# Mixture-of-experts stage of a two-layer transformer kernel: the weighting of each group moves from GpSimd into VectorE's product, all low parts of split weights move to VectorE, and ScalarE's copies move up

## The chip, the cores and the metric

The kernel runs on the eight cores of one Trainium2 chip, each core on its own 128 rows of the input, with the same program and the same weights and nothing exchanged between them. The time of a run is that of the slowest core, in microseconds (us). Each core has TensorE (PE, matmuls, with its weight loads as PEld), VectorE (DVE), ScalarE (ACT), GpSimd (POOL) and SyncE (SP), which here only issues DMAs. The engines meet only through semaphores.

## The reference

For each row block x (128 x 256) the reference computes

```
x = x + cross_attention0(layernorm(x), ctx)      # 16 query heads, 4 key heads
x = x + moe(layernorm(x))                        # the stage of this change
x = x + cross_attention1(layernorm(x), ctx)      # int8 fake quantisation around it
x = x + bit_linear_ffn(layernorm(x))             # ternary weights

def moe(x):                                      # 32 experts, 8 chosen, hidden 96
    combine = weights of the experts kept for each row, 0 for the others    # 128 x 32
    for e in experts:
        g, u = split(x @ w_gu[e].T)              # 96 columns each
        out += (silu(g) * u) @ w_d[e].T * combine[:, e]
```

All inputs and outputs are float32. Every expert is computed for every row, and the combine weights do the choosing.

## The kernel before, in words

The 32 experts are taken in 8 groups (g = 0 to 7) of four, so a group has 4 x 96 = 384 hidden columns. One group passes through this chain:

- TensorE `gate_up(g)` (L490): x times the gate and the up weights, into two PSUM banks; three pairs of banks take turns.
- ScalarE `silus(g)` (L1149): silu of the gate bank, into `silu`.
- VectorE `gate_times_up(g)` (L883): silu times the up bank, into `gu`, one instruction of 384 columns.
- GpSimd `weigh(g)` (L1329): `gu` times the four combine weights of the group, spread over 96 columns each, into `h0`, one instruction.
- TensorE `turn_hidden(g)` (L523): three transposes of `h0` into PSUM.
- ScalarE `keep_hidden(g)` (L1155) copies them back to SBUF.
- TensorE `down(g)` (L536): times the down weights, added into one PSUM bank for all groups.

Two forms of matmul are used. Groups 0 to 3 have `gate_up` in float32 as it stands (L519). For groups 4 to 7 both factors are split into a high part, which ScalarE makes by a copy into the type fp32r (`high_gate_up`, L1164, two halves of 768 columns a group), and a low part, float32 minus the high part; three products, high x high, high x low and low x high, are added (L511 to L513). `down` is split so in groups 1, 3, 4, 5 and 6 (L553 to L555): ScalarE copies the high part of the weights (`high_down`, L1171), someone subtracts for the low part (`low_down`), and VectorE also makes the low part of the turned hidden values (`low_hidden`, L908). Who subtracts: of each gate-and-up half pair, GpSimd makes the first (L1338) and VectorE the second (L897); of the down weights VectorE makes four and GpSimd that of group 5 (L1344). `gate_up(g)` of a split group waits for both low halves before its first matmul.

TensorE's order is written out (L558 to L569): three `gate_up` ahead, then `turn_hidden(g)`, `gate_up(g + 3)`, `down(g)` for g = 0 to 4, with `turn_hidden(5)` before `down(4)`, and then `turn_hidden(g + 1)`, `down(g)` for 5 to 7. The orders of VectorE (L913 to L939), ScalarE (L1183 to L1215) and GpSimd (L1350 to L1369) are written out too; each engine runs its list strictly in order, and an instruction that waits holds all behind it. The lists also carry work for the last layer: VectorE clips and rounds two 128 x 2048 weight arrays (`clipped_wf`, `ternary_wf`), ScalarE scales them (`raw_wf`), GpSimd fills `v1b`, which the second attention reads (L1351, L1369). When the last `down` is in, VectorE begins the layer norm of the second attention (L942), and everything after is one chain.

The weights of the groups (`wm`, 1152 KB each) are loaded by SyncE in the order of the groups (L313), issued long before.

Of the kernel before, what the change touches and what calls it, by code (L numbers as in the profile page):

```python
# [55 lines left out]
POOL_DOWN = 5  # L56
VECTOR_DOWN = tuple(g for g in SPLIT_DOWN if g != POOL_DOWN)
# [20 lines left out]
logits r_max ex comb x_hi x_lo wgu_hi wgu_lo0 wgu_lo1 wdn_hi wdn_lo wdn_lo_pool  # L78
gate_up silu gu weighed h_turned h_hi h_split h_kept down
# [11 lines left out]
def build(nc, io, out):  # L91
    with ExitStack() as ctx:
# [122 lines left out]
        gu = sb("gu", [P, 3, GW])  # L215
        h0 = sb("h0", [P, 2, GW])
# [105 lines left out]
        def _(pe):  # L322
# [167 lines left out]
            def gate_up(g):  # L490
# [9 lines left out]
                if g >= 3:  # L500
                    pe.wait_ge(s["gu"], g - 2)
# [21 lines left out]
            def turn_hidden(g):  # L523
                pe.wait_ge(s["weighed"], g + 1)
                if g == 0:
                    pe.wait_ge(s["r_max"], 1)
                    pe.wait_ge(s["ex"], 1)
                if g == LEAD:
                    pe.wait_ge(s["gu"], LEAD + 2)
# [4 lines left out]
                turn(turned_bank(g), h0[:, g % 2], GT, "h_turned")  # L534

            def down(g):  # L536
# [7 lines left out]
                else:  # L544
                    if g == POOL_DOWN:
                        pe.wait_ge(s["wdn_lo_pool"], 1)
                    else:
                        pe.wait_ge(s["wdn_lo"], VECTOR_DOWN.index(g) + 1)
# [132 lines left out]
        def _(dve):  # L681
# [165 lines left out]
            def low_x():  # L847
# [31 lines left out]
            nc.vector.scalar_tensor_tensor(comb[:, :], sel[:, :], tinv[:, 1:2], r_prob[:, 0:NE], ALU.mult, ALU.mult  # L879
                                           ).then_inc(s["comb"], 1)  # L880
# [16 lines left out]
            def low_gate_up(g):  # L897
                dve.wait_ge(s["wgu_hi"], 2 * (g - LEAD) + 2)
                at = slice(WGU // 2, WGU)
                nc.vector.tensor_tensor(wgl[:, g % 2, at], wm[:, g, at], wgh[:, g % 2, at].bitcast(F32), ALU.subtract  # L900
                                        ).then_inc(s["wgu_lo1"], 1)
# [36 lines left out]

# [110 lines left out]
        def _(act):  # L1049
# [99 lines left out]
            def silus(g):  # L1149
                act.wait_ge(s["gate_up"], g + 1)  # L1150
                if g >= 2:
                    act.wait_ge(s["gu"], g - 1)
# [119 lines left out]
        def _(pool):  # L1272
# [56 lines left out]
            def weigh(g):  # L1329
                pool.wait_ge(s["gu"], g + 1)  # L1330
                if g == 0:
                    pool.wait_ge(s["comb"], 1)
                if g >= 2:
                    pool.wait_ge(s["h_turned"], g - 1)
                nc.gpsimd.tensor_tensor(by_head(h0[:, g % 2, :], EG), by_head(gu[:, g % 3, :], EG),  # L1335
                                        spread(comb[:, g * EG:(g + 1) * EG], INTER), ALU.mult).then_inc(s["weighed"], 1)

            def low_gate_up(g):  # L1338
                pool.wait_ge(s["wgu_hi"], 2 * (g - LEAD) + 1)
                at = slice(0, WGU // 2)  # L1340
                nc.gpsimd.tensor_tensor(wgl[:, g % 2, at], wm[:, g, at], wgh[:, g % 2, at].bitcast(F32), ALU.subtract  # L1341
                                        ).then_inc(s["wgu_lo0"], 1)

            def low_down(g):  # L1344
                pool.wait_ge(s["wdn_hi"], SPLIT_DOWN.index(g) + 1)
                high, low = down_place(g)
                nc.gpsimd.tensor_tensor(low, wm[:, g, WGU:], high.bitcast(F32), ALU.subtract).then_inc(s["wdn_lo_pool"], 1)
# [95 lines left out]
```

## Time and profile before

| | us |
|---|---|
| three runs | 125.52, 114.95, 115.85 |
| median of them | 115.85 |
| profiled execution, its own time | 113.98 |
| its span on the slowest core (core 3) | 112.2 |
| spans of all cores | 110.3 to 112.2 |
| busy of that span: PE / DVE / ACT / POOL | 101.1 / 69.3 / 66.1 / 44.3 |

The time of the profiled execution is the span of its slowest core and 1.8 us around it. Times in the rows below count from the start of the span of core 3. The groups' stage runs there from 43.4 us, where the first `gate_up` starts, to 78.8, where VectorE starts on its result. PE's busy time covers pipelined matmuls whose ends are modelled, so that of two neighbouring rows the difference of the starts tells what the first one costs; the idle time in brackets and the engine that ended it tell where PE stood still.

### The profile page before, as it was taken

Reading aid. Unit: us, or ns where it says so; the run is one execution under the profiler, and the core shown is the slowest. Engines: PE = TensorE matmul, PEld = TensorE weight load, DVE = VectorE, ACT = ScalarE, POOL = GpSimd, SP = SyncE. Lnnn points to the kernel's source line nnn. Section 1 sums busy time; section 2 is a strip of 40 time slices with the busy share of each in tenths; the row PEclk is TensorE's granted clock in tenths of the full one; section 3 lists DMA queues with packets and bytes.
Section 4 is the critical chain, followed back from the end, with each engine's and each line's share of the span. In section 5 each row is a group of like instructions: output and inputs, shape, how many; then the busy total and the mean of one; then the engine's idle time right before and its main releaser. Section 6 shows DMA issues by size and latency. Waiting matters only on the chain.

```text
span 112.2 us, 1853 instructions; the slowest of 8 cores (110.3 to 112.2 us)
## 1 busy us (share of the span) xinstructions
PE 101.1 (90%) x646; PEld 84.8 (76%) x646; DVE 69.3 (62%) x179; ACT 66.1 (59%) x133; POOL 44.3 (39%) x49
## 2 busy tenths in 40 slices
PE   6959999999999999999949977999978999898990
PEld 6836999968857887556649966998956999684980
DVE  2212733948977253899854698485846648395971
ACT  2212224587848918997663977278739962664650
POOL 2030330376433001058996959971340035060400
PEclk9999999999999999999999999999999995799999
DMA  1989999999999999999999980000000000000001
GB/s 4 245 261 321 323 285 299 358 319 362 332 349 331 332 331 358 345 335 348 335 340 310 301 267 8 0 0 0 0 3 6 0 0 0 6 0 3 0 0 47
DMA packets 4331, 20.94 MB, mean 187 GB/s; under 512 B 737, under 2 KB 1249, under 8 KB 2786
## 3 DMA queue, kind: packets, MB, share of 16 engines
q1 hardware_dynamic: 4176, 20.69, 56.3%
q10 hardware_dynamic: 146, 0.13, 0.4%
q8 instruction: 5, 0.08, 0.3%
q14 instruction: 4, 0.03, 0.1%
HBM read 20.69 MB, written 0.13 MB: 186 GB/s over the span
## 4 chain that ended last, share of the span: by engine, by line
PE 58%; DVE 12%; ACT 10%; POOL 8%; issue 6%; DMA 4%; ACTq 0%; DVEq 0%; POOLq 0%
PE psum L356 6%; PE psum L331 6%; PE psum L410 6%; PE psum L325 5%; POOL wgl L1341 4%; PE psum L403 4%; DMA x<-in_x 4%; PE psum L387 3%; PE psum L613 3%; PE psum L376 3%; POOL h L1335 3%; PE psum L601 2%; ACT wf L1181 2%; PE psum L511 2%; PE psum L363 2%
## 5 line engine op out<-in xcount | busy, mean ns | idle before, releaser
L331 PE MATMUL psum<-ones 128*128 128x128 f32 x138 | 20.0, 305 | 1.1 <-DVE ones L726 1.1
L331 PEld LDWEIGHTS psum<-ones 128*128 128x128 f32 x138 | 19.0, 218 | 2.0 <-DVE ones L726 1.1
L1335 POOL TENSOR_TENSOR h<-gu,comb 128x384 f32<-128x384 f32 x8 | 10.3, 1296 | 9.7 <-DVE gu L887 8.8
L519 PE MATMUL psum<-wm,xn_t 128*128 128x384 f32 x32 | 10.7, 489 | 0.0
L1341 POOL TENSOR_TENSOR wgl<-wm,wgh 128x768 fp32r<-128x768 f32 x4 | 9.4, 2360 | 0.0
L519 PEld LDWEIGHTS psum<-wm,xn_t 128*128 128x128 f32 x32 | 5.9, 190 | 3.7
L511 PE MATMUL psum<-wgh,xh 128*128 128x384 f32 x16 | 5.7, 355 | 3.3 <-POOL wgl L1341 2.7
L1153 ACT ACTIVATE silu<-psum,rstd 128x384 f32<-128x384 f32 x8 | 4.6, 580 | 5.9 <-PE psum L513 5.2
L1080 ACT ACTIVATE prob<-sc,nmax 128x128 f32<-128x128 f32 x16 | 6.2, 390 | 3.2 <-DVE nmax L774 3.2
L356 PEld LDWEIGHTS psum<-xn_t,wq 128*128 128x128 f32 x64 | 7.5, 192 | 0.5 <-issue 0.5
L1299 POOL TENSOR_TENSOR q_norm<-q_eps,neg_half 128x4 f32<-128x4 f32 x4 | 4.0, 1008 | 9.5 <-DVE q_eps L756 9.5
L356 PE MATMUL psum<-xn_t,wq 128*128 128x128 f32 x64 | 7.7, 276 | 0.0
L410 PE MATMUL psum<-wo,o_t 128*128 128x256 f32 x32 | 7.6, 380 | 0.0
L900 DVE TENSOR_TENSOR wgl<-wm,wgh 128x768 fp32r<-128x768 f32 x4 | 5.5, 1370 | 2.4 <-ACT wgh L1169 2.4
L768 DVE SCALAR_TENSOR_TENSOR sc<-psum,q_norm,mask 128x128 f32<-128x128 f32 x16 | 4.5, 343 | 4.0 <-PE psum L387 4.0
L887 DVE TENSOR_TENSOR gu<-silu,psum 128x384 f32<-128x384 f32 x8 | 4.4, 547 | 4.0 <-ACT silu L1153 3.9
L410 PEld LDWEIGHTS psum<-wo,o_t 128*128 128x128 f32 x32 | 5.8, 190 | 1.1 <-issue 0.5
L1169 ACT ACTIVATE wgh<-wm 128x768 fp32r<-128x768 f32 x8 | 6.3, 840 | 0.0
L1283 POOL TENSOR_TENSOR rstd<-vpe,neg_half 128x1 f32<-128x1 f32 x4 | 2.2, 551 | 9.7 <-DVE vpe L840 5.5
L1181 ACT ACTIVATE wf<-wf,ginv 128x2048 f32<-128x2048 f32 x3 | 6.0, 1997 | 0.0
L511 PEld LDWEIGHTS psum<-wgh,xh 128*128 128x128 f32 x16 | 3.0, 188 | 4.0 <-issue 4.0
L1385 POOL TENSOR_TENSOR gate_b<-bias,gate_b 1x1024 fp32r<-1x1024 f32 x1 | 2.4, 2380 | 8.6 <-ACT gate_b L1239 8.6
(240 smaller groups left out, 250.8 us busy)
## 6 DMA issues: line engine op xcount, KB each, us to landing
wm<-in_wm SPq DMA_DIRECT2D x8, 1152.0 KB, 28.4
wq<-in_wq SPq DMA_DIRECT2D x4, 512.0 KB, 8.7
wo<-in_wo SPq DMA_DIRECT2D x4, 512.0 KB, 13.7
bias<-in_bias SPq DMA_DIRECT2D x1, 1408.0 KB, 37.6
wf<-in_gate_w SPq DMA_DIRECT2D x1, 1024.0 KB, 18.8
wf<-in_val_w SPq DMA_DIRECT2D x1, 1024.0 KB, 20.9
wf<-in_out_w SPq DMA_DIRECT2D x1, 1024.0 KB, 36.3
wkv<-in_wk SPq DMA_DIRECT2D x1, 512.0 KB, 6.4
```

The costliest lines, as they stand in the source:

```text
L325: last = nc.tensor.transpose(to[:, c * P:(c + 1) * P], src[:, c * P:(c + 1) * P], ident[:, :])
L331: nc.tensor.matmul(to[:, 0:P], ones[:, :], ones[:, :], start=True, stop=True)
L356: last = nc.tensor.matmul(q_bank[g % 2][:, r * S:(r + 1) * S], wq[:, g, c, r * HD0:(r + 1) * HD0], xn_t[:, 0, c, :], start=c == 0, stop=c ...
L410: last = nc.tensor.matmul(bank[ACC][:, 0:D], o_t[:, g % 2, r * S:(r + 1) * S], wo[:, h, :], start=h == 0, stop=h == NH0 - 1)
L511: nc.tensor.matmul(to, xh[:, c, :], high, start=c == 0, stop=False)
L519: last = nc.tensor.matmul(gu_bank[g % 3][half][:, 0:GW], xn_t[:, 1, c, :], wm[:, g, at:at + GW], start=c == 0, stop=c == KC - 1)
L900: nc.vector.tensor_tensor(wgl[:, g % 2, at], wm[:, g, at], wgh[:, g % 2, at].bitcast(F32), ALU.subtract).then_inc(s["wgu_lo1"], 1)
L1080: last = nc.scalar.activation(prob[:, g % 2, r * S:(r + 1) * S], sc[:, g % 2, r * S:(r + 1) * S], ACT.Exp, bias=nmax[:, h:h + 1], accum_ou ...
L1169: nc.scalar.activation(wgh[:, g % 2, at], wm[:, g, at], ACT.Copy).then_inc(s["wgu_hi"], 1)
L1181: nc.scalar.activation(wf[:, j, :], wf[:, j, :], ACT.Copy, bias=RND, scale=ginv[:, j:j + 1]).then_inc(s["wf_raw"], 1)
L1335: nc.gpsimd.tensor_tensor(by_head(h0[:, g % 2, :], EG), by_head(gu[:, g % 3, :], EG), spread(comb[:, g * EG:(g + 1) * EG], INTER), ALU.mul ...
L1341: nc.gpsimd.tensor_tensor(wgl[:, g % 2, at], wm[:, g, at], wgh[:, g % 2, at].bitcast(F32), ALU.subtract).then_inc(s["wgu_lo0"], 1)
```

## The change

- `weigh` and `gate_times_up` become one VectorE function, `weighed_gate_times_up(g)`: four scalar_tensor_tensor instructions of 96 columns, (up x combine weight of the expert) x silu, straight into `h0`. The tile `gu` and its semaphore go; who waited for `gu` waits for `weighed`. `h0` has three buffers instead of two, and the function waits for `h_turned` of three groups before.
- GpSimd's `low_gate_up` and `low_down` go. VectorE's `low_gate_up` takes a half at a time, and makes both halves of groups 4 to 7; `low_down(5)` is VectorE's.
- `gate_up(g)` of a split group waits for the low part of each half ahead of that half's matmuls.
- In ScalarE's list the copies of the high parts stand sooner: group 4's before `silus(2)`, group 5's before `silus(3)`, group 6's and 7's ahead of `keep_hidden(2)` and `keep_hidden(3)`.
- In VectorE's list `clipped_wf(0)`, `ternary_wf(0)`, `clipped_wf(1)` stand later.
- GpSimd has left only the two memsets, behind waits for `gate_up` of group 0 and for the last `weighed`, and the addition into `v1b` after them.

```diff
-                    pe.wait_ge(s["wgu_lo0"], g - LEAD + 1)
-                    pe.wait_ge(s["wgu_lo1"], g - LEAD + 1)
                     for half in range(2):
+                        pe.wait_ge(s["wgu_lo"], 2 * (g - LEAD) + half + 1)
                         for c in range(KC):
...
-            def gate_times_up(g):
+            def weighed_gate_times_up(g):
                 dve.wait_ge(s["silu"], g + 1)
                 if g >= 3:
-                    dve.wait_ge(s["weighed"], g - 2)
-                nc.vector.tensor_tensor(gu[:, g % 3, :], silu[:, g % 2, :], gu_bank[g % 3][1][:, 0:GW], ALU.mult).then_inc(s["gu"], 1)
+                    dve.wait_ge(s["h_turned"], g - 2)
+                for e in range(EG):
+                    at = slice(e * INTER, (e + 1) * INTER)
+                    last = nc.vector.scalar_tensor_tensor(h0[:, g % 3, at], gu_bank[g % 3][1][:, at], comb[:, g * EG + e:g * EG + e + 1],
+                                                          silu[:, g % 2, at], ALU.mult, ALU.mult)
+                last.then_inc(s["weighed"], 1)
...
-            gate_times_up(0)
+            weighed_gate_times_up(0)
             low_x()
+            weighed_gate_times_up(1)
+            low_gate_up(LEAD, 0)
+            low_gate_up(LEAD, 1)
+            weighed_gate_times_up(2)
+            low_down(1)
+            low_gate_up(LEAD + 1, 0)
+            weighed_gate_times_up(3)
+            low_hidden(1)
+            low_gate_up(LEAD + 1, 1)
+            weighed_gate_times_up(4)
             clipped_wf(0)
-            gate_times_up(1)
-            ternary_wf(0)
-            gate_times_up(2)
-            low_down(1)
-            low_gate_up(LEAD)
-            gate_times_up(3)
-            low_hidden(1)
-            low_gate_up(LEAD + 1)
-            gate_times_up(4)
-            clipped_wf(1)
-            low_gate_up(LEAD + 2)
-            gate_times_up(5)
+            low_gate_up(LEAD + 2, 0)
+            low_gate_up(LEAD + 2, 1)
+            weighed_gate_times_up(5)
             low_down(3)
             low_hidden(3)
-            low_gate_up(LEAD + 3)
-            gate_times_up(6)
+            low_gate_up(LEAD + 3, 0)
+            low_gate_up(LEAD + 3, 1)
+            weighed_gate_times_up(6)
             low_down(4)
             low_hidden(4)
-            gate_times_up(7)
+            ternary_wf(0)
+            low_down(5)
+            weighed_gate_times_up(7)
             low_hidden(5)
             low_down(6)
             low_hidden(6)
-
+            clipped_wf(1)
             ternary_wf(1)
...
             silus(1)
+            high_gate_up(LEAD, 0)
+            high_gate_up(LEAD, 1)
             silus(2)
             keep_hidden(0)
             high_down(1)
-            high_gate_up(LEAD, 0)
-            high_gate_up(LEAD, 1)
+            high_gate_up(LEAD + 1, 0)
+            high_gate_up(LEAD + 1, 1)
             silus(3)
             keep_hidden(1)
-            high_gate_up(LEAD + 1, 0)
-            high_gate_up(LEAD + 1, 1)
             silus(4)
-            keep_hidden(2)
             high_gate_up(LEAD + 2, 0)
             high_gate_up(LEAD + 2, 1)
+            keep_hidden(2)
             silus(5)
             high_down(3)
-            keep_hidden(3)
             high_gate_up(LEAD + 3, 0)
             high_gate_up(LEAD + 3, 1)
+            keep_hidden(3)
...
-            weigh(0)
+            pool.wait_ge(s["gate_up"], 1)
             nc.gpsimd.memset(v1b[:, :, HD1:VW], 1.0)
-            weigh(1)
-            weigh(2)
-            low_gate_up(LEAD)
-            weigh(3)
-            low_gate_up(LEAD + 1)
-            weigh(4)
-            low_gate_up(LEAD + 2)
-            weigh(5)
-            low_gate_up(LEAD + 3)
-            weigh(6)
-            low_down(POOL_DOWN)
-            weigh(7)
-
+            pool.wait_ge(s["weighed"], NG)
             nc.gpsimd.memset(units[:, :], 0.0).then_inc(s["units_zeroed"], 1)
```

## Rows read from the trace of the kernel before

**Rows 1.** Cores: span, and mean granted TensorE clock.

```profile
core 1: 111.4 us, clock 0.999
core 3: 112.2 us, clock 0.985
```

**Rows 2.** The page's granted clock in 40 slices of 2.8 us, in tenths.

```profile
PEclk9999999999999999999999999999999995799999
```

**Rows 3.** Waits, 43 to 80 us: who waited for whom, total, times, longest.

```profile
PE psum L511 <- POOL wgl L1341: 2.7, 2, 1.7
```

**Rows 4.** TensorE in order of time: start, us, operation, idle before and releaser.

```profile
55.38 0.49 PE L325 MATMUL psum<-ident,h 128*128 128x128 f32 x3
57.61 0.41 PE L511 MATMUL psum<-wgh,xh 128*128 128x384 f32 x1 [1.74 <-POOL wgl L1341]
...
59.79 0.28 PE L553 MATMUL psum<-wdh,hh 128*128 128x256 f32 x1
61.11 0.42 PE L511 MATMUL psum<-wgh,xh 128*128 128x384 f32 x1
...
63.28 1.46 PE L542 MATMUL psum<-wm,h_t 128*128 128x256 f32 x6
64.57 0.49 PE L325 MATMUL psum<-ident,h 128*128 128x128 f32 x3
65.73 0.41 PE L511 MATMUL psum<-wgh,xh 128*128 128x384 f32 x1 [0.66 <-DVE wgl L900]
...
70.37 0.41 PE L511 MATMUL psum<-wgh,xh 128*128 128x384 f32 x1 [0.93 <-POOL wgl L1341]
...
77.33 1.46 PE L542 MATMUL psum<-wm,h_t 128*128 128x256 f32 x6
```

**Rows 5.** VectorE in order of time, scalar_tensor_tensor in the attention and at the end.

```profile
18.86 1.12 DVE L768 SCALAR_TENSOR_TENSOR sc<-psum,q_norm,mask 128x128 f32<-128x128 f32 x4 [1.74 <-PE psum L387]
19.91 0.15 DVE L756 TENSOR_SCALAR q_eps<-psum 128x4 f32<-128x4 f32 x1
...
109.60 0.48 DVE L1046 SCALAR_TENSOR_TENSOR y<-psum,unit,x3b 128x256 f32<-128x256 f32 x1 [0.52 <-PE psum L676]
```

**Rows 6.** VectorE in order of time, in the groups' stage.

```profile
61.08 1.22 DVE L891 TENSOR_SCALAR wf<-wf 128x2048 f32<-128x2048 f32 x1
63.39 2.19 DVE L900 TENSOR_TENSOR wgl<-wm,wgh 128x768 fp32r<-128x768 f32 x1 [1.09 <-ACT wgh L1169]
...
65.97 0.94 DVE L906 TENSOR_TENSOR wdl<-wm,wdh 128x768 fp32r<-128x768 f32 x1
66.84 0.54 DVE L910 TENSOR_TENSOR hl<-psum,hh 128x384 fp32r<-128x384 f32 x1
67.31 1.11 DVE L900 TENSOR_TENSOR wgl<-wm,wgh 128x768 fp32r<-128x768 f32 x1
```

**Rows 7.** GpSimd in order of time.

```profile
62.94 1.82 POOL L1341 TENSOR_TENSOR wgl<-wm,wgh 128x768 fp32r<-128x768 f32 x1
...
73.98 0.83 POOL L1335 TENSOR_TENSOR h<-gu,comb 128x384 f32<-128x384 f32 x1 [0.56 <-DVE gu L887]
...
74.89 1.33 POOL L1369 TENSOR_TENSOR v1b<-v,bias 128x256 f32<-128x256 f32 x1
```

**Rows 8.** ScalarE in order of time.

```profile
50.19 0.57 ACT L1153 ACTIVATE silu<-psum,rstd 128x384 f32<-128x384 f32 x1
...
52.96 1.57 ACT L1169 ACTIVATE wgh<-wm 128x768 fp32r<-128x768 f32 x2
54.43 0.58 ACT L1153 ACTIVATE silu<-psum,rstd 128x384 f32<-128x384 f32 x1
55.91 0.49 ACT L1162 ACTIVATE hh<-psum 128x384 fp32r<-128x384 f32 x1 [0.90 <-PE psum L325]
```

**Rows 9.** Loads of the group weights: issues, first and last start, times to landing.

```profile
L314 SPq DMA_DIRECT2D wm<-in_wm x8: 586/1191/5768, 13.7 to 22.5; - x8
...
DMA to landing us min/median/max: 22.8/28.4/38.0
```

More of the change, by code:

```diff
@@ L54 @@
 WHOLE_DOWN = tuple(g for g in range(NG) if g not in SPLIT_DOWN)
-POOL_DOWN = 5
-VECTOR_DOWN = tuple(g for g in SPLIT_DOWN if g != POOL_DOWN)
 WARM_START, WARM_KEYS, WARM_QUERY, WARM_MAXIMA, WARM_NORM, WARM_PROBS, WARM_LAST, WARM_OUT, WARM_HIDDEN = 11, 1, 12, 6, 15, 2, 1, 6, 15
@@ L77 @@
 q_made q_kept q_sq ssq q_eps q_norm scores scores_read maxima exps sums_inverted probs p_turned p_kept pv o_kept y0 x1_added
-logits r_max ex comb x_hi x_lo wgu_hi wgu_lo0 wgu_lo1 wdn_hi wdn_lo wdn_lo_pool
-gate_up silu gu weighed h_turned h_hi h_split h_kept down
+logits r_max ex x_hi x_lo wgu_hi wgu_lo wdn_hi wdn_lo
+gate_up silu weighed h_turned h_hi h_split h_kept down
 k1_made k1_kept v1_made v1_kept v1_ready pair_mask keys1
@@ L214, in build @@
         silu = sb("silu", [P, 2, GW])
-        gu = sb("gu", [P, 3, GW])
-        h0 = sb("h0", [P, 2, GW])
+        h0 = sb("h0", [P, 3, GW])
         h0_t = sb("h0_t", [P, 2, GW])
@@ L500, in gate_up @@
                 if g >= 3:
-                    pe.wait_ge(s["gu"], g - 2)
+                    pe.wait_ge(s["weighed"], g - 2)
                 if g >= LEAD:
                     pe.wait_ge(s["x_lo"], 1)
-                    pe.wait_ge(s["wgu_lo0"], g - LEAD + 1)
-                    pe.wait_ge(s["wgu_lo1"], g - LEAD + 1)
                     for half in range(2):
+                        pe.wait_ge(s["wgu_lo"], 2 * (g - LEAD) + half + 1)
                         for c in range(KC):
@@ L528, in turn_hidden @@
                 if g == LEAD:
-                    pe.wait_ge(s["gu"], LEAD + 2)
+                    pe.wait_ge(s["weighed"], LEAD + 2)
                 if 1 <= g < LEAD:
@@ L533, in turn_hidden @@
                     wait_kept(pe, g - 2)
-                turn(turned_bank(g), h0[:, g % 2], GT, "h_turned")
+                turn(turned_bank(g), h0[:, g % 3], GT, "h_turned")
             def down(g):
@@ L544, in down @@
                 else:
[L545 to L548, printed above, removed]
+                    pe.wait_ge(s["wdn_lo"], SPLIT_DOWN.index(g) + 1)
                     place = down_place(g)
@@ L878, in _ @@
             chained(nc.vector.tensor_tensor(sel[:, :], rest[:, 0:NE], r_prob[:, 0:NE], ALU.not_equal))
[L879 to L883 removed]
+            chained(nc.vector.scalar_tensor_tensor(comb[:, :], sel[:, :], tinv[:, 1:2], r_prob[:, 0:NE], ALU.mult, ALU.mult))
+            def weighed_gate_times_up(g):
                 dve.wait_ge(s["silu"], g + 1)
                 if g >= 3:
[L886 to L887 removed]
+                    dve.wait_ge(s["h_turned"], g - 2)
[4 more added lines that the diff above has]
+                last.then_inc(s["weighed"], 1)
             def clipped_wf(j):
@@ L895, in ternary_wf, with low_gate_up @@
                 nc.vector.tensor_scalar(w_ffn[:, j, :], wf[:, j, :], RND, None, ALU.subtract).then_inc(s["wf_ready"], 1)
-            def low_gate_up(g):
-                dve.wait_ge(s["wgu_hi"], 2 * (g - LEAD) + 2)
-                at = slice(WGU // 2, WGU)
+            def low_gate_up(g, half):
+                dve.wait_ge(s["wgu_hi"], 2 * (g - LEAD) + half + 1)
+                at = slice(half * WGU // 2, (half + 1) * WGU // 2)
                 nc.vector.tensor_tensor(wgl[:, g % 2, at], wm[:, g, at], wgh[:, g % 2, at].bitcast(F32), ALU.subtract
-                                        ).then_inc(s["wgu_lo1"], 1)
+                                        ).then_inc(s["wgu_lo"], 1)
             def low_down(g):
@@ L1151, in silus @@
                 if g >= 2:
-                    act.wait_ge(s["gu"], g - 1)
+                    act.wait_ge(s["weighed"], g - 1)
                 nc.scalar.activation(silu[:, g % 2, :], gu_bank[g % 3][0][:, 0:GW], ACT.Silu, scale=rstd[:, 1:2]).then_inc(s["silu"], 1)
@@ L1327, in _ @@
             inverse_std(2)
[L1329 to L1347, printed above, removed]
-            weigh(0)
-            nc.gpsimd.memset(v1b[:, :, HD1:VW], 1.0)
-            weigh(1)
-            weigh(2)
-            low_gate_up(LEAD)
-            weigh(3)
-            low_gate_up(LEAD + 1)
-            weigh(4)
-            low_gate_up(LEAD + 2)
-            weigh(5)
-            low_gate_up(LEAD + 3)
-            weigh(6)
-            low_down(POOL_DOWN)
-            weigh(7)
+            pool.wait_ge(s["gate_up"], 1)
+            nc.gpsimd.memset(v1b[:, :, HD1:VW], 1.0)
+            pool.wait_ge(s["weighed"], NG)
             nc.gpsimd.memset(units[:, :], 0.0).then_inc(s["units_zeroed"], 1)
```

## The prediction, written before the changed kernel was run

> **What bounds the kernel now.** I read the spans of the cores first. Core 3 is the slowest, 112.2 us against 111.4 for core 1 [rows 1]; the granted clock shows why: on core 3 it falls from full speed, 2.4 GHz, towards half in two slices near 90 us, long after the stage of this change [rows 2]. In the groups' stage it is full.
>
> Then the waits of that stage, and TensorE in order of time. TensorE is nearly always at work; it stands still for more than 0.5 us three times: 1.74 us ahead of gate_up(4) and 0.93 ahead of gate_up(7) for a low half of GpSimd, 0.66 ahead of gate_up(6) for one of VectorE [rows 3, 4]. Even the last is GpSimd's doing: that subtraction took 2.19 us where one of its size takes 0.94 [rows 6], and GpSimd was at its own from 62.94 to 64.76 [rows 7]; 64.76 plus some 0.8 is where VectorE's ended, 65.58. A GpSimd subtraction of 768 columns takes 1.82 us at best [rows 7], twice VectorE's. So GpSimd sets the pace from 55.6 to 70.4, and the three waits, 3.3 us, are what can be won there. The stage ends when down(7), started at 77.33, is through after 1.46: 78.8 [rows 4].
>
> **The change, part by part.** What VectorE gains in work decides, so its prices come first. They are differences of starts, which is what a queue costs.
>
> - A subtraction of 768: 65.97 to 66.84, 0.87, result after 0.94. A product or subtraction of 384: 66.84 to 67.31, 0.47, result after 0.55 [rows 6]. A clip of 2048: 1.22 [rows 6], which I take for the rounding too.
> - The four instructions of 96 columns. Four of 128 columns with a PSUM source, an SBUF source and a per-row scalar, as here, go from 18.86 to 19.91: 0.262 each. 256 columns take 0.48 against some 0.34 for 128 (1.12 less three times 0.262), 1.1 ns a column [rows 5], so 96 take 0.035 less: 0.23 each, 0.92 a group, result after 1.0. The bounds are 0.20 and, nothing overlapping, 0.31 each.
>
> VectorE gets 8 x (0.92 - 0.47) = 3.6 us for the weights, four first halves and low_down(5), 5 x 0.87 = 4.4; in all 8.0 us. It loses the blocking by GpSimd, about 1.2 us at 63.39 and less elsewhere.
>
> ScalarE gets nothing new. A copy costs 0.74 (1.47 for two, 52.96 to 54.43) [rows 8]. silu(1) ends at 50.76, so group 4's high halves are ready at 51.5 and 52.2 instead of 53.8 and 54.5. That needs the weights in: issues run from 13.7 to 22.5, landings take 22.8 to 38.0 us [rows 9], so group 0 landed at 36.5 and group 7 at 60.5, 3.4 apart, group 4 at about 50.1 and group 5 at 53.5. The new copies of groups 4, 5 and 7 start at 50.7, 53.8 and 62.7: no wait, though groups 4 and 5 come within 0.7. What is moved back, silu(2) to 52.1 and keep_hidden(0) to 53.1, is needed by down(0) only at 54.1.
>
> Now the walk, TensorE's prices from [rows 4]: split gate_up 2.17, down with the next turn 1.32 split, down 1.29 whole, turn 0.25.
>
> 1. weigh(0) waits for silu(0), whose end released VectorE's product at 48.4 and does so now, ready at 49.4, and turn(0) has TensorE's three gate_up before it until 51.2. turn(1) stands at 55.38 as before. VectorE: weigh(1) 50.8 (on silu(1)), low halves of group 4 ready at 52.7 and 53.5. gate_up(4) starts at 55.6 instead of 57.61: **2.0 us won**.
> 2. VectorE goes on without a gap: weigh(2) 53.5, low_down(1) 54.4, half 55.2, weigh(3) 56.1, low_hidden(1) ready 57.6, half ready 58.4. TensorE: down(1) 57.8, gate_up(5) 59.1, down(2) 61.3, turn(3) 62.6.
> 3. silu(4) waits for gate_up(4) and releases weigh(4) at 58.6; clip 59.5; halves of group 6 ready at 61.6 and 62.5. gate_up(6) starts at 62.85 instead of 65.73: **2.9 won**.
> 4. ScalarE after gate_up(5) (61.5): silu(5), high_down(3), two copies, then the copy of the turned group 3, ready at 64.7: 61.5 + 0.48 + 0.74 + 1.47 + 0.49. The copies moved ahead of it cost here. low_hidden(3) runs 64.7 to 65.3, down(3) starts at 65.45 after 0.4 of waiting, gate_up(7) at 66.8 instead of 70.37: **3.6 won**.
> 5. From there VectorE is late. From 64.73 it has low_hidden(3) 0.47, two halves 1.74, weigh(6) 0.92, low_down(4) 0.87, low_hidden(4) 0.47, ternary_wf(0) 1.14 to 1.22, low_down(5) 0.87, weigh(7) 0.92 and low_hidden(5) 0.55, so low_hidden(5) is ready at 72.7. TensorE has turned group 6 by 70.8 and waits: down(5) at 72.85. This **new wait, 2.0 us**, gives back more than half of the gain.
> 6. GpSimd's addition into v1b, released by weigh(7) at 72.2, now falls on low_down(6). It takes about 0.5 us alone (384 columns 0.83, 768 1.82 [rows 7]), and by what 63.39 showed, VectorE's subtraction stands behind it: 0 to 1.2 us, I take 0.3, as it starts 0.2 later. low_hidden(6) ready at 74.3; down(6) 74.45, down(7) 75.5, end 77.0 instead of 78.8.
>
> Clip and rounding after low_hidden(6) end at 76.7, just before VectorE is wanted. **Sum: 1.8 us won.** The stages behind are one chain and move as they are.
>
> On one point a rule speaks against the change. The row shows four instructions overlapping, 1.12 us for four of 0.34 [rows 5]. The Trainium skill, "VectorE: DVE Perf Modes", section "The DRAIN you can't avoid", says that the next VectorE instruction waits until the one before has drained. By that rule each of the four costs its full 0.31 and the walk ends at 78.5, 0.3 won; the row disagrees.
>
> Against the profiled execution, 113.98, the sum gives 112.2. The other two comparable runs are 114.95 and 115.85, 115.4 in the middle, which give 113.6. I take **113.6**; a measurement of this kernel can tell about 2%, 2.3 us, from no change.
>
> **The rivals.**
>
> - *More is won.* If the last waits shrink (a 96-column instruction 0.20, no clash on v1b) the walk ends at 76.5, 2.3 won; with the new wait gone altogether 3.8. Without a clock fall the slowest core has 0.8 less again [rows 1]. For it: the waits of before all go. Against: VectorE's list in step 5 has no gap. 112.3 for 3.1 won. Chance 0.29.
> - *VectorE becomes the bound so far that it is slower.* Place: steps 3 to 6. If small instructions don't overlap (0.34 each) and each subtraction takes 1.1, as at 67.31 [rows 6], a group costs 0.45 + 0.46 more, and the walk ends at 82.1, 3.3 later: 118.7. It decides when the whole list from 52 us on costs 1.8 us more, that is with small instructions at 0.34 and nothing else, or subtractions at 1.1 and nothing else. Against: 67.31 had GpSimd running beside it, and now nothing does. Chance 0.09, over 2% 0.07.
> - *Instructions don't overlap, by the rule above:* 0.3 won, 115.1. Chance 0.06.
> - *The clock falls on the new wait.* TensorE idles 2.0 us in one piece at 70.8, more than the 1.74 that cost nothing [rows 2, 4]. A fall as on core 3 costs 0.8 (its lead over core 1) to 2.2 (0.5 and 0.3 of two slices of 2.8): 114.4 to 115.8. Chance 0.09.
> - *The copies don't come sooner,* as the loads are late on some core: a core 1 us later there would lose step 1, not step 5, where VectorE is the bound. 113.8 to 114.5. Chance 0.03.
>
> **The numbers.** Forecast 0.44, 1.3 to 2.3 won, 112.7 to 114.6 about 113.6, or from 111.7 by the profiled execution. Faster by over 2%: the first rival, and a little of the forecast: 0.32. Within 2%: the rest of the forecast and the small ones, 0.61. Slower 0.07. The range 111.7 to 116.0 reaches from 2.3 won on the profiled execution to nothing won on the slower run; outside are the slower rival and the top of the first.
>
> **What would show it.** gate_up(4) behind turn(1) with no wait; no wait at L511; VectorE without a gap from 65 to 74; one wait of about 2 us at L553, put down to `hl` of group 5; the 96-column instructions 0.23 apart; subtractions at 0.94 but for the one beside v1b. Wrong it would be if the small instructions start over 0.3 apart, if PE waits at L325 for `h0`, or if ScalarE waits for a load.

## The result and the profile after

The changed kernel takes 114.25 us in the median of 14 runs, against 115.07 for the kernel before in 14 runs beside it, 0.8 us less. In some runs the cores of a die have a mean clock near 0.82 and the time is some 10% longer; the ratios and intervals here leave these out, and with them every run more than 1.5% above the fastest of its kernel. So compared the ratio is 0.987, 95% interval 0.982 to 0.992: 1.5 us less (0.9 to 2.0), and less than the 2% that can be told without doubt. Forecast were 113.6 us and 1.8 us less.

The slowest core tells little here, as it differs from run to run. So I read each core of the profiled execution for itself. In the view of one line, the first start of the float32 gate_up gives the start of the stage; VectorE's row for the third norm gives its end. For core 1:

```profile
L515 PE MATMUL psum<-wm,xn_t x32: 486/486/569, 42.5 to 52.9; 128*128 128x384 f32 x32
```

```profile
76.24 0.43 DVE L685 BATCH_NORM_STATS2 stats<-psum 128x6 f32<-128x256 f32 x1 [0.32 <-PE psum L538]
```

The stage takes 76.24 - 42.5 = 33.7 us there, and the rest of the span, 108.5 - 76.2, is 32.3. The same subtraction for all cores, with ScalarE's time of waiting for weight loads from the view of waits:

| core | 0 | 1 | 2 | 3 | 4 | 5 | 6 | 7 |
|---|---|---|---|---|---|---|---|---|
| stage before | 35.5 | 35.5 | 35.5 | 35.5 | 35.5 | 35.5 | 35.5 | 35.5 |
| stage after | 34.6 | 33.7 | 34.8 | 33.7 | 34.4 | 34.1 | 33.8 | 34.2 |
| ScalarE waiting for loads, after | 1.1 | 0 | 1.4 | 0 | 0.8 | 0.7 | 0.2 | 0.8 |
| rest of the span, before | 32.3 | 32.3 | 32.3 | 33.4 | 32.3 | 32.3 | 32.3 | 32.2 |
| rest of the span, after | 32.3 | 32.3 | 32.2 | 32.3 | 35.0 | 32.3 | 32.3 | 32.3 |

Three things stand in it. On the two cores without a load wait the stage is 1.75 us shorter than before. On the others it is less so: ScalarE waits there for group weights, which it did on no core before, and the stage is 0.1 to 1.1 us longer than on the two. ScalarE's first copy shows it, on core 1, which finds group 4's weights there, and on core 2, which waits for them:

```profile
49.83 1.57 ACT L1169 ACTIVATE wgh<-wm 128x768 fp32r<-128x768 f32 x2
```

```profile
51.50 1.58 ACT L1169 ACTIVATE wgh<-wm 128x768 fp32r<-128x768 f32 x2 [1.07 <-DMA wm<-in_wm]
```

And the rest is the same on both sides but for single cores, the ones whose clock falls after 90 us: core 3 before, core 4 after. The view of the cores (span, mean granted clock), where the answer to [rows 1] is

```profile
core 1: 108.5 us, clock 1.000
core 2: 110.0 us, clock 1.000
core 3: 109.1 us, clock 1.000
core 4: 112.7 us, clock 0.970
```

TensorE of core 1 in order of time, which answers [rows 4] (its stage starts 0.8 us sooner than that of core 3 before; add that to compare with the walk):

```profile
54.55 0.49 PE L322 MATMUL psum<-ident,h 128*128 128x128 f32 x3
54.80 0.42 PE L507 MATMUL psum<-wgh,xh 128*128 128x384 f32 x1
...
62.02 0.42 PE L507 MATMUL psum<-wgh,xh 128*128 128x384 f32 x1
...
65.91 0.42 PE L507 MATMUL psum<-wgh,xh 128*128 128x384 f32 x1
...
71.83 0.39 PE L546 MATMUL psum<-wgh,hh 128*128 128x256 f32 x1 [1.71 <-DVE hl L906]
```

No gate_up waits any more: group 4's follows the transposes at once. The one long wait is new, ahead of down(5). VectorE of the same core shows why; this answers [rows 6] (the lines that name `wgl` at L902 are `low_down`):

```profile
63.88 0.56 DVE L906 TENSOR_TENSOR hl<-psum,hh 128x384 fp32r<-128x384 f32 x1 [0.44 <-ACT hh L1162]
64.35 1.82 DVE L896 TENSOR_TENSOR wgl<-wm,wgh 128x768 fp32r<-128x768 f32 x2
66.09 0.99 DVE L881 SCALAR_TENSOR_TENSOR h<-psum,comb,silu 128x96 f32<-128x96 f32 x4
66.99 0.95 DVE L902 TENSOR_TENSOR wgl<-wm,wgh 128x768 fp32r<-128x768 f32 x1
67.86 0.55 DVE L906 TENSOR_TENSOR hl<-psum,hh 128x384 fp32r<-128x384 f32 x1
68.32 1.22 DVE L891 TENSOR_SCALAR w_ffn<-wf 128x2048 bf16<-128x2048 f32 x1
69.45 0.95 DVE L902 TENSOR_TENSOR wgl<-wm,wgh 128x768 fp32r<-128x768 f32 x1
70.32 0.99 DVE L881 SCALAR_TENSOR_TENSOR h<-psum,comb,silu 128x96 f32<-128x96 f32 x4
71.23 0.55 DVE L906 TENSOR_TENSOR hl<-psum,hh 128x384 fp32r<-128x384 f32 x1
71.69 1.36 DVE L902 TENSOR_TENSOR wgl<-wm,wgh 128x768 fp32r<-128x768 f32 x1
72.98 0.55 DVE L906 TENSOR_TENSOR hl<-psum,hh 128x384 fp32r<-128x384 f32 x1
```

From 63.88 to 73.5 it never stops. From start to start a group of four small instructions costs 0.90 (66.09 to 66.99), a subtraction 0.87 (66.99 to 67.86). Only the subtraction at 71.69 is long, 1.36; beside it GpSimd runs the addition into v1b:

```profile
71.51 0.72 POOL L1336 TENSOR_TENSOR v1b<-v,bias 128x256 f32<-128x256 f32 x1
```

### The profile page after: what moved, and what is told of

Same layout as the page of the kernel before. It is cut to its first block, busy times and chain, and to the rows that moved or that the text cites. A ratio compares the mean times of both kernels' runs of the same rounds, so it can differ in the third digit from the quotient of the medians.

```text
span 112.7 us, 1863 instructions; the slowest of 8 cores (108.5 to 112.7 us)
## 1 busy us (share of the span) xinstructions
PE 103.2 (92%) x646; PEld 86.7 (77%) x646; DVE 73.9 (66%) x208; ACT 65.9 (58%) x133; POOL 21.4 (19%) x36
## 4 chain that ended last, share of the span: by engine, by line
DMA 30%; PE 26%; SPq 17%; DVE 15%; ACT 5%; issue 4%; ACTq 0%; DVEq 0%
DMA wm<-in_wm 30%; SPq L311 7%; PE psum L328 6%; PE psum L606 4%; SPq L309 3%; DVE h L881 2%; PE psum L322 2%; DVE wgl L902 2%; SPq L304 2%; SPq L297 2%; PE psum L594 2%; DVE hl L906 2%; DVE wgl L896 2%; ACT wgh L1169 1%; PE psum L538 1%
## 5 line engine op out<-in xcount | busy, mean ns | idle before, releaser
L328 PE MATMUL psum<-ones 128*128 128x128 f32 x138 | 20.9, 314 | 1.1 <-DVE ones L719 1.1
L328 PEld LDWEIGHTS psum<-ones 128*128 128x128 f32 x138 | 19.9, 227 | 2.1 <-DVE ones L719 1.1
L881 DVE SCALAR_TENSOR_TENSOR h<-psum,comb,silu 128x96 f32<-128x96 f32 x32 | 7.9, 307 | 1.4 <-ACT silu L1153 1.4
L896 DVE TENSOR_TENSOR wgl<-wm,wgh 128x768 fp32r<-128x768 f32 x8 | 7.4, 950 | 0.4 <-ACT wgh L1169 0.4
L509 PE MATMUL psum<-wgh,xl 128*128 128x384 f32 x16 | 5.4, 337 | 0.0
L508 PE MATMUL psum<-wgl,xh 128*128 128x384 f32 x16 | 5.4, 336 | 0.0
L606 PEld LDWEIGHTS psum<-v1b,p_t 128*128 128x128 f32 x32 | 4.8, 228 | 0.0
L606 PE MATMUL psum<-v1b,p_t 128*128 128x17 f32 x32 | 4.7, 281 | 0.0
```

The costliest lines, as they stand in the source:

```text
L328: nc.tensor.matmul(to[:, 0:P], ones[:, :], ones[:, :], start=True, stop=True)
L606: last = nc.tensor.matmul(to, p1_t[:, j, r * S:(r + 1) * S], v1b[:, h, :], start=True, stop=True)
L881: last = nc.vector.scalar_tensor_tensor(h0[:, g % 3, at], gu_bank[g % 3][1][:, at], comb[:, g * EG + e:g * EG + e + 1], silu[:, g % 2, at] ...
```

## The experiments

The kernels of this section ran on three chips, with the kernel before beside them on each. I compare the stage on single cores whose clock is full during it, in the profiled execution, and beside it the median span of the full-clock cores: all cores with a mean clock of at least 0.996, over all runs of a kernel. For the kernel before that median is 111.4, 111.1 and 111.4 us on the three chips. "Load wait" is ScalarE's time of waiting for weight loads, as in the table. Where no ratio is given there were too few runs to form one.

### The copies back at their old places

```diff
             silus(1)
-            high_gate_up(LEAD, 0)
-            high_gate_up(LEAD, 1)
             silus(2)
             keep_hidden(0)
             high_down(1)
+            high_gate_up(LEAD, 0)
+            high_gate_up(LEAD, 1)
...
```

(and so for groups 5 to 7, as before the change)

> The changed kernel with ScalarE's list as it was before the change (the copies of group 4 to 7 at their old places). Theory A, the walk with the prediction's prices: the low halves of group 4 are again ready 2 us later, VectorE, which now has 8 us more to do, stands still for about 2 us before its first half of group 4 and never makes that up, so TensorE waits about 2 us at down(1) or gate_up(4) and 2 us again at down(5); the stage from the first gate_up to the layer norm takes 35.4 us on every core, against 33.7 for the changed kernel on its cores without a load wait and 35.45 before: no faster than before, time 115. No core waits for a load. Theory B, the moved copies matter little since VectorE's list is the bound anyway: stage 33.7 to 34.2, time 114.

Measured: stage 35.2 us on cores 1 to 4, whose clock is full during it, no load wait on any core, full-clock cores 110.8. VectorE of core 4:

```profile
50.16 0.99 DVE L881 SCALAR_TENSOR_TENSOR h<-psum,comb,silu 128x96 f32<-128x96 f32 x4 [0.97 <-ACT silu L1153]
53.21 1.83 DVE L896 TENSOR_TENSOR wgl<-wm,wgh 128x768 fp32r<-128x768 f32 x2 [2.05 <-ACT wgh L1169]
```

and its TensorE:

```profile
59.10 0.39 PE L546 MATMUL psum<-wdh,hh 128*128 128x256 f32 x1 [1.74 <-DVE hl L906]
...
73.53 0.39 PE L546 MATMUL psum<-wgh,hh 128*128 128x256 f32 x1 [1.70 <-DVE hl L906]
```

Theory A. VectorE idles 2.05 us from 51 on, TensorE waits 1.74 for it at down(1), and the wait at down(5) stays. Of the change's 1.75 us on an on-time core, 1.5 (35.2 to 33.7) hang on the moved copies; the rest of the change alone is worth some 0.3 (35.5 to 35.2).

### Only the weighing on VectorE

```diff
-                nc.vector.tensor_tensor(gu[...], silu[...], up bank, ALU.mult).then_inc(s["gu"], 1)
+                for e in range(EG): nc.vector.scalar_tensor_tensor(h0[..., at], up bank[:, at], comb[...], silu[..., at], ...)
...
-            weigh(0) ... weigh(7)        # GpSimd; its low_gate_up and low_down stay
```

> The kernel before with one part of the change alone: VectorE weighs each group in the product's pass (four instructions of 96 columns), GpSimd keeps its first halves and low_down(5), ScalarE's list and the rest of VectorE's stand as before. Theory A, GpSimd was late because of the eight weighings and the order they force on it: its halves now start as soon as ScalarE's copies are there, the waits ahead of gate_up(4), (6), (7) shrink to 0.6, 0.2 and 0.2 us, the wait ahead of down(5) is 0.9, and the stage takes 32.6 to 33.3 us, less than the 33.7 of the whole change: time about 113. Theory B, the two engines' subtractions still block each other (2.19 us where 0.94 is enough), which neither list shows: each pair of halves costs 1 us more, stage 34.5 to 35, time about 114.5.

Measured: stage 35.0 to 35.2 us on all eight cores, full-clock cores 111.1. Theory B, and a little worse than it. VectorE of core 0, and GpSimd:

```profile
54.76 2.57 DVE L905 TENSOR_TENSOR wgl<-wm,wgh 128x768 fp32r<-128x768 f32 x1
...
63.23 1.96 DVE L905 TENSOR_TENSOR wgl<-wm,wgh 128x768 fp32r<-128x768 f32 x1 [0.65 <-ACT wgh L1174]
...
67.35 2.13 DVE L905 TENSOR_TENSOR wgl<-wm,wgh 128x768 fp32r<-128x768 f32 x1
```

```profile
54.03 2.48 POOL L1337 TENSOR_TENSOR wgl<-wm,wgh 128x768 fp32r<-128x768 f32 x1 [7.52 <-ACT wgh L1174]
...
62.55 1.83 POOL L1337 TENSOR_TENSOR wgl<-wm,wgh 128x768 fp32r<-128x768 f32 x1 [3.34 <-ACT wgh L1174]
...
66.25 2.41 POOL L1337 TENSOR_TENSOR wgl<-wm,wgh 128x768 fp32r<-128x768 f32 x1 [1.87 <-ACT wgh L1174]
```

Each VectorE subtraction that starts beside one of GpSimd's ends 0.8 us after GpSimd's has: 62.55 + 1.83 = 64.38, and 63.23 + 1.96 = 65.19. The two work one after the other, by these three pairs. The Trainium skill, "SBUF — State Buffer", section "SBUF: two separate sides", says that a VectorE instruction with two SBUF inputs and a GpSimd instruction that reads SBUF block each other for the whole instruction. The trace agrees.

### Only the low parts on VectorE

```diff
-                for e in range(EG): nc.vector.scalar_tensor_tensor(h0[...], ...)
+                nc.vector.tensor_tensor(gu[...], silu[...], up bank, ALU.mult).then_inc(s["gu"], 1)
...
+            weigh(0) ... weigh(7)        # on GpSimd, nothing else of this stage there
```

> The changed kernel with GpSimd weighing again (VectorE's product is one instruction of 384 columns, 0.47 us instead of 0.92); all low parts are VectorE's and the copies stand sooner. Theory A, VectorE's load is what made the wait at down(5): with 3.6 us less on VectorE that wait falls from 1.7 to 1.4 only, as weighing on GpSimd (1.5 us) and the order around weigh(7) stay in the way, VectorE's tail is shorter, stage about 33.0 us, time about 113.3. Theory B, GpSimd's weighing (two SBUF sources) again blocks VectorE's subtractions, each of which then takes 1.1 to 1.5 us instead of 0.94: stage 34 to 35.

Measured: stage 33.0 us on core 4 with 0.3 us of load wait, 33.5 with 1.1, 34.0 to 35.1 with 1.3 to 2.7; full-clock cores 109.5; ratio 0.979 (0.976 to 0.982). The wait at down(5) is 1.13 on core 4. Both theories have a part: the stage is as A says, and beside a weighing a subtraction takes 1.33 to 1.58 us, but mostly where VectorE has time. So the half of the change that gains is the low parts and the copies together. Here the weighing's move costs VectorE more than it frees.

### The roundings later, and the addition into v1b

```diff
             low_hidden(4)
-            ternary_wf(0)
             low_down(5)
...
             low_hidden(6)
+            ternary_wf(0)
             clipped_wf(1)
-            ternary_wf(1)
...
             keep_probs1(1)
...
+            ternary_wf(1)
...
             floor_and_inverse_std(3, 0)
+            (the addition into v1b, from ahead of it)
```

> The changed kernel with three pieces moved off VectorE's list before low_hidden(6): ternary_wf(0) behind low_hidden(6), ternary_wf(1) into the second attention, where VectorE waits 1.8 us for transposes, and GpSimd's addition into v1b behind its two powers of the third norm. Theory A, VectorE's list from low_hidden(3) on is the bound, item by item: the wait at down(5) falls by the 1.13 us of ternary_wf(0), from 1.70 to about 0.6, low_down(6) takes 0.94 instead of 1.36, and the stage takes 32.3 us on cores without a load wait, 1.4 us less than the changed kernel; time 112.5. Theory B, what ends the wait is ScalarE's copy of the turned group 5 or TensorE's own order: the wait stays above 1.3 and the stage at 33.4.

Measured: stage 33.0, 33.4, 34.0, 35.2 us on cores 6, 5, 4, 7 with 0.9, 1.4, 2.0, 3.4 of load wait; the changed kernel has 34.8 at 1.4. TensorE's wait at down(5), core 5:

```profile
72.51 0.39 PE L546 MATMUL psum<-wgh,hh 128*128 128x256 f32 x1 [0.56 <-DVE hl L906]
```

1.15 us less than the 1.71 above, and the moved rounding costs 1.13 (68.32 to 69.45): Theory A. The 32.3 us that it gives for a core without a load wait can't be read here, as each of these cores has one. But 32.6 us follow the stage instead of 32.3, and the page of this core has the cause, VectorE's quantising of the third norm, 0.34 elsewhere:

```profile
78.82 0.68 DVE L716 TENSOR_SCALAR whole<-centred,inv 128x256 f32<-128x256 f32 x1
```

GpSimd's addition ran from 78.62 to 79.34. Moved off one VectorE instruction it had landed on another.

### The addition into v1b alone, later still

```diff
-            (the addition into v1b, ahead of floor_and_inverse_std(3, 0))
...
             nc.gpsimd.tensor_tensor(wp_lo[...], ..., ALU.subtract).then_inc(s["wp_split"], 1)
+            (the addition into v1b)
```

> The changed kernel with GpSimd's addition into v1b moved behind its subtraction for wp_lo in the second attention. Theory A, this addition (0.73 us from 72.99) is what makes low_down(6) take 1.36 us instead of 0.94: it takes 0.94 now, down(6) starts 0.32 to 0.42 sooner, and the stage takes 33.3 to 33.4 us on a core without a load wait; what follows the stage stays at 32.3 us. Theory B, low_down(6) is slow for another reason (ScalarE's copy or TensorE reading the same memory): 1.36 as before.

Measured, in a single run: on core 4, with 0.2 of load wait, the stage takes 33.5 us and 32.3 follow; the other cores have 33.9 to 36.4 with 0.7 to 3.2. low_down(6):

```profile
72.69 0.95 DVE L902 TENSOR_TENSOR wgl<-wm,wgh 128x768 fp32r<-128x768 f32 x1
```

Theory A: 0.41 less on the instruction. On the stage it is 0.3 (33.8 for the changed kernel at the same wait), by one core against one.

### Group 4's weights loaded before group 3's

```diff
-            for g in range(NG):
+            for g in (0, 1, 2, 4, 3, 5, 6, 7):
                 sp.dma_start(wm[:, g, :], io["wm"][g]).then_inc(wm_in[g], 16)
```

> The changed kernel with one thing moved: SyncE issues the load of group 4's weights before that of group 3 (order 0, 1, 2, 4, 3, 5, 6, 7). Theory A, what makes the stage last 34.1 to 34.8 us on cores whose weights land late, against 33.7 on the others, is ScalarE's wait for group 4's weights ahead of its first copy (0.56 to 1.07 us there), which VectorE's full list hands on to the end: that wait is gone, and the stage takes 33.7 to 34.1 on every core, time about 113.3. What could take its place: group 3's weights, wanted by gate_up(3) at 51.5, land 0 to 0.5 us late on the latest cores. Theory B, the lateness is that of the whole chip's memory traffic, and group 5's copy at 53.8 waits for as much as group 4's did: stage still 34.1 to 34.8 on these cores.

Measured: stage 34.1 to 36.7 us, load waits 0.7 to 3.3 us on every core; full-clock cores 110.6, ratio 1.003 (0.996 to 1.010). Theory B. On core 1 group 5's copy waits instead of group 4's, and TensorE at gate_up(3) as well:

```profile
57.52 1.59 ACT L1169 ACTIVATE wgh<-wm 128x768 fp32r<-128x768 f32 x2 [3.27 <-DMA wm<-in_wm]
```

```profile
53.14 2.85 PE L515 MATMUL psum<-wm,xn_t 128*128 128x384 f32 x8 [1.03 <-DMA wm<-in_wm]
```

This order doesn't help: the wait moves on to the next load.

### One megabyte less in front of the group weights

```diff
-            for j in range(2):
-                sp.dma_start(wf[:, j, :], io[("gate_w", "val_w")[j]])...
+            sp.dma_start(wf[:, 0, :], io["gate_w"])...
             for g in range(NG):
                 sp.dma_start(wm[:, g, :], io["wm"][g])...
+            sp.dma_start(wf[:, 1, :], io["val_w"])...
...
-                act.wait_ge(s[f"wf_in{j}"], 16)
+                act.wait_ge(s[f"wf_in{0 if j == 1 else j}"], 16)
...
-            raw_wf(1)                    # ahead of silus(1)
...
             keep_hidden(6)
+            act.wait_ge(s["wf_in1"], 16)
+            raw_wf(1)
             keep_hidden(7)
```

> The changed kernel with 1 MB less in front of the group weights: SyncE loads the second array of the last layer's weights behind the group weights, and ScalarE scales it behind its last copy but one. The size of that array is taken from the first array instead, so this part of the computation is another. Theory A, loads in the order of 3 us per MB are what ends ScalarE's waits on late cores: every group lands some 3 us sooner, no core waits for a load at ScalarE's copies, and all eight cores show the stage at 33.7 us, as the on-time cores of the changed kernel, while the changed kernel beside it shows 33.7 to 36 by core; spans of all cores lie within the spread of their first stage's start. Theory B, the cores wait for something else that comes late with the loads (a slower start of the stage, the semaphores): the stage still varies by core.

This kernel leaves out the size of the second array and takes the first's, so its output is not the reference's. Measured: the stage takes 33.7 us on all eight cores; two of them wait for a load, 0.2 and 0.7 us, which costs nothing. The changed kernel on the same chip (below) has 33.7 to 35.8. ScalarE of core 2, no wait at the copies of groups 4 and 5:

```profile
49.33 1.57 ACT L1169 ACTIVATE wgh<-wm 128x768 fp32r<-128x768 f32 x2
...
53.02 1.58 ACT L1169 ACTIVATE wgh<-wm 128x768 fp32r<-128x768 f32 x2
```

Theory A. This is the test that settles the spread by core: it is the loads. ScalarE also had 1.9 us less to do ahead of the first copy, but that brings the copy forward (49.33 on core 2, 51.50 in the changed kernel) and alone would have made the waits longer, not shorter. Full-clock cores 109.3 against 110.7 for the changed kernel.

### The three moves together, and with more idle matmuls

The kernel of the three moves has the roundings later, the addition behind wp_lo, and group 4's weights first.

> The changed kernel with three things moved: ternary_wf(0) behind low_hidden(6) and ternary_wf(1) into the second attention, the addition into v1b behind the subtraction for wp_lo, and group 4's weights loaded before group 3's. If the causes found so far add up, the stage takes 32.3 us on a core without a load wait and up to 32.8 on the others, and 32.3 us follow it (the 0.35 us more that followed where the addition stood behind the two powers came from it blocking a VectorE instruction of the norm, 0.68 us instead of 0.35): spans of 107.5 to 108.5 on cores at full clock, time 112 to 112.5, 2.5% less than before. If they don't add up, TensorE's own list (its work alone from turn(1) on) or the late loads hold it at 33 or more.

Measured: stage 32.8 to 33.9 us with 1.3 to 2.0 of load wait, 36.1 on core 1 with 2.9, where the clock also falls (0.91 from 40 to 60 us); 32.35 follow at full clock; full-clock cores 108.8; ratio 0.989 (0.969 to 1.010). The "up to 32.8 on the others" holds on one core of eight, and the full-clock spans of the profiled execution are 108.8 to 109.0 where 107.5 to 108.5 were expected: the loads hold the stage, in this order too. Whether the other causes add up is not shown here; the kernel of two moves below tells. The kernel with more idle matmuls has the three moves and

```diff
-... WARM_QUERY, WARM_MAXIMA ... = ... 12, 6 ...
+... WARM_QUERY, WARM_MAXIMA ... = ... 14, 8 ...
```

> The kernel of the three moves with 14 instead of 12 idle matmuls behind the last down, and 8 instead of 6 ahead of the first transposes of the second attention. Theory A, the clock falls in the second attention (at 85.3 us on core 4 of the changed kernel's profile, which then took 2.7 us more than the others, at 88.7 on core 3 of before, 1.1 more) since TensorE has little to do there on a core whose stretches fall that way: with more work fewer cores show a clock below 0.99, and the slowest core gains 1 us at most. Theory B, two matmuls more change nothing in how often it falls, and cost 0 to 0.4 us: time as that of the three moves or slightly more.

Measured: 32.35 us follow the stage, as without; full-clock cores 109.2; a clock below 0.99 but no lower than 0.96 on 15 of 42 cores, against 24 of 54 for the three moves and 9 of 38 for the two moves below, together 33 of 92. Theory B, as far as 42 cores can tell. The expectation puts the fall of the changed kernel's core 4 at 85.3 us; the trace has the clock full up to 90, 0.69 from 90 to 92 and 0.50 from 92 to 96.

### The two moves with the old order of loads

> The changed kernel with two of the three moves, the roundings and the addition into v1b, and the loads in their old order. Theory A, the new order of loads only moved the wait from group 4 to group 5 and put one on TensorE: without it the stage takes 32.3 us on a core without a load wait and about 0.65 us more for each us of waiting, so on the same chip the median core has a span 0.8 to 1.4 us below that of the changed kernel. Theory B, the load order did help the late cores: this kernel is slower than the one of the three moves.

Measured: stage 32.2 us on core 1, which has no load wait, 33.0 to 34.3 on the others with 1.0 to 2.8; full-clock cores 109.4, changed kernel 110.7; ratio to before 0.975 (0.958 to 0.993). The 32.3 expected without a wait is met to 0.1, so the rounding and the clash on v1b add up. The median core is 1.3 us below the changed kernel's. Against the three moves, from another chip, this doesn't tell which order of loads is better.

### The two moves, and the weighing on GpSimd

```diff
-                for e in range(EG): nc.vector.scalar_tensor_tensor(h0[...], ...)
+                nc.vector.tensor_tensor(gu[...], silu[...], up bank, ALU.mult).then_inc(s["gu"], 1)
...
+            weigh(0) ... weigh(7)        # on GpSimd
```

> The two moves, and the weighing back on GpSimd, where it has nothing else to do in this stage (VectorE's product in one pass of 384 columns). Theory A: VectorE's list is shorter by 0.45 us a group, of which the last three groups count, 1.4 us; GpSimd's weighing makes a VectorE subtraction beside it take 1.3 to 1.6 us instead of 0.94 now and then (five times in the kernel with the low parts alone moved, 1.8 us in all, about half of them where VectorE is the bound): stage 31.7 to 32.4 us without a load wait, against 32.3 for the two moves. Theory B: the blocking eats all of it, stage above 32.5.

Measured: stage 31.9 us on core 7 without a load wait, 32.1 to 33.6 on cores 2 to 6 with 1.0 to 2.1; full-clock cores 108.6, 2.8 less than the kernel before and 2.1 less than the changed one on that chip. The fastest of its six runs took 112.13 us; on that chip the fastest are 112.50 for the two moves, 113.70 for the changed kernel and 115.48 for the kernel before. TensorE of core 7 has no wait above 0.2 us left in the stage. Near the end a subtraction of VectorE's still meets a weighing:

```profile
69.94 1.11 DVE L900 TENSOR_TENSOR wgl<-wm,wgh 128x768 fp32r<-128x768 f32 x1
...
72.09 1.16 DVE L900 TENSOR_TENSOR wgl<-wm,wgh 128x768 fp32r<-128x768 f32 x1
```

Theory A, with subtractions of 1.1 to 1.6 us beside a weighing. Of all versions its full-clock cores are the fastest; that it beats the others as a whole rests on these cores and on one run, not on an interval.

### The changed kernel again

> The changed kernel itself, for comparison on the same chip: stage 33.7 us on cores without a load wait, up to 1.5 us more on others, ratio to before 0.985 to 0.99.

Measured: ratio 0.986 (0.968 to 1.003). The stage takes 33.7 us on core 3, no load wait; 34.6, 34.9, 35.1, 35.3, 35.5 with 1.1, 1.3, 1.5, 1.8, 2.0 of waiting, and 35.3 and 35.8 on the cores with 3.0 and 3.2. Of the sixteen cores of the two profiled executions three have no load wait. Up to 2 us of waiting, 0.8 to 0.9 of each us reach the end of the stage here (35.5 less 33.7, at 2.0); in the first execution it was 0.5 to 0.8 (34.1 at 0.7, 34.6 at 1.1).

## Why the prediction came out as it did

**What held.** Steps 1 to 4 hold to about 0.1 us on cores without a load wait. With 0.8 added, core 1 starts gate_up(4) at 55.6 (walk 55.6), gate_up(6) at 62.8 (62.85), gate_up(7) at 66.7 (66.8), down(5) at 72.6 (72.85), the norm at 77.0 (77.0). The three old waits are gone, the new one is 1.71 where 2.0 was said: down(5) starts 0.2 sooner than in the walk, and the last transpose ends 0.15 later than its 70.8. Moving the rounding took 1.15 of it, so step 5's account, that VectorE's list sets this wait, is shown. The price of the small instructions is 0.226 apart, 0.23 said.

**The rule on draining.** The trace of after decides it as that of before did: four instructions of 0.307 take 0.99, and the next one starts 0.90 to 0.91 after the first. At 0.307 each, nothing overlapping, it would have been 1.2. The rival built on that is out. It stood on the Trainium skill, "VectorE: DVE Perf Modes", section "The DRAIN you can't avoid", which says that the next instruction waits for the pipe to empty, and in the same paragraph that one which isn't held starts earlier. The trace agrees with the second.

**What missed: the loads.** "The new copies start at 50.7, 53.8 and 62.7: no wait" fails on six cores of eight, and "if ScalarE waits for a load" was one of the signs by which the prediction would be wrong. The landings were interpolated from the trace of core 3 alone: group 4's weights at 50.1, 0.6 us ahead of the copy. In the trace of after they are there by 49.83 on core 1, and land at about 51.5 on core 2 and 51.85 on core 0, each in the time of its own core. So a margin of 0.6 us on one core says little about another. The cores differed before the change too; for core 2 in the execution of [rows 9], whose core 3 has a median of 28.4, the view reads

```profile
DMA to landing us min/median/max: 23.1/30.6/39.7
```

That median by itself doesn't tell which core will wait, as the loads are also issued at different times (the last at 20.9 us there, at 22.5 on core 3): after the change core 1 has 30.1 and no wait, core 7 29.4 and a wait of 0.8.

The last rival held this case, loads late on some core, at 113.8 to 114.5 and a chance of 0.03, and the measured 114.25 lies in that range as well as in the forecast's. Its condition came true on most cores, but its reason, that a late core "would lose step 1, not step 5", did not. From 52 us on VectorE's list has gaps of only 0.24 and 0.44 us on core 1, so most of what it starts late it ends late: core 2 waited 1.4 and its stage is 1.1 longer, with the wait at down(5) still 1.70. The experiment with 1 MB less in front showed the other side, 33.7 on all eight. This is where the difference lies between 1.75 us on an on-time core and the 0.7 to 1.4 that the late ones show (35.5 less 34.8 and 34.1).

**How near the number is.** The walk's 1.8 us is the 1.75 of two cores. Two small misses cancel in it: VectorE's list is 0.1 ahead of the walk at low_hidden(5), and the clash at low_down(6) is 0.1 dearer. For the time of the slowest core 1.8 was forecast and 1.5 (0.9 to 2.0) measured by the ratio, 0.8 by the medians. Neither the load waits nor which core's clock falls was in the sum, so that 113.6 comes within 0.7 of 114.25 is in part luck.

**The clash.** That at low_down(6) was put at 0.3; it cost 0.41 on the instruction and, by one core, 0.3 on the stage.

**The clock.** It didn't fall on the new wait: the mean is 1.000 on seven of the eight cores, and on core 4 it falls after 90 us, as on core 3 before [rows 2]. Of all cores with a mean clock of at least 0.96, over all runs, it is below 0.99 on 70 of 215 in the kernel before and on 37 of 146 in the changed one. The change doesn't bring the falls. What decides on which core they come is open; four more idle matmuls made no difference that the runs can show.

**The slower rival** asked for small instructions at 0.34 or subtractions at 1.1. Neither came, as no GpSimd instruction runs beside them but one. Put back GpSimd's halves, as in the kernel with the weighing alone, and subtractions of 1.4 to 2.6 us are there and the gain is not.

**Where the gain comes from** is narrower than the sum told. The walk read all of it as one. By the runs, 1.5 of the 1.75 us need the copies moved (35.2 to 33.7). Low parts and copies moved, with the weighing left on GpSimd, are worth 2.5 (35.5 to 33.0, at 0.3 of load wait); the weighing alone, with copies and low parts as before, 0.3 to 0.5. Whole, the change takes 33.8 at 0.2 of load wait: once the low parts are on VectorE, moving the weighing as well costs 0.8, since it fills the list whose last item sets the end. With the roundings out of that list it costs 0.3 (32.2 against 31.9). These are single cores, and for the 0.8 of two chips. The copies moved alone were not run. In the trace of before GpSimd comes from its weighings to its first subtraction only at 54.84, 1 us after the copy that it needs:

```profile
54.84 2.52 POOL L1341 TENSOR_TENSOR wgl<-wm,wgh 128x768 fp32r<-128x768 f32 x1
```

So sooner copies could gain little at gate_up(4) by themselves; that is argued, not shown.

## What to carry to other kernels

Where an engine's list becomes nearly full, most of a wait ahead of it reaches the end: when a change moves work sooner, read when its inputs land on all cores, not on the one whose page is shown, and compare the margin with the spread. Work that another stage needs (a rounding, an addition) belongs behind the last thing that the bound engine owes to this stage; and before moving an instruction of GpSimd, look at which two-input VectorE instructions stand where it will land. Moving two jobs off an engine together may hide that one of them was better left.

## What the runs showed of the hardware

- VectorE and GpSimd subtractions from SBUF ran one after the other (VectorE's ended 0.8 us after GpSimd's in three pairs), and a short addition of GpSimd's too stretches a VectorE instruction: 0.72 us of addition made 0.95 into 1.36, and 0.34 into 0.68 for a tensor_scalar with a single tensor source.
- Weights land at different times on the eight cores of one execution: group 4's were there by 49.8 us on core 1 and landed at about 51.5 on core 2. The median from issue to landing of the same eight loads was 28.4 us on core 3 and 30.6 on core 2 before, but which core waits doesn't follow from it.
- One fall of the granted clock after 90 us, to 0.50 from 94 to 96 us on core 3 before, costs a core 1.1 us (33.4 instead of 32.3 behind the stage); the longer one, 0.50 from 92 to 96 on core 4 after, costs 2.7 (35.0). Set beside the 1.5 us of the whole change, the first is less and the second more.
